# Token heads one half step earlier beside the expert blocks of a hybrid transformer kernel

**Trace summary.** The page is one execution under the profiler, slowest core; times in us unless marked ns, Lnnn a source line. Parts: engine busy times, 40 slices in busy tenths (PEclk is TensorE's granted clock), DMA queues, the critical chain, the costliest instruction groups (busy, mean ns, idle before and its releaser), DMA issues.

```text
span 1430.1 us, 17951 instructions
## 1 busy us (share of the span) xinstructions
PE 1286.3 (90%) x7040; PEld 960.6 (67%) x7040; DVE 733.2 (51%) x1695; ACT 419.8 (29%) x909; POOL 79.7 (6%) x69
## 2 busy tenths in 40 slices
PE   6889998998999989888788899989989999898888
PEld 5568574765766769666666775747657667796656
DVE  4543287695447456424433333886944474564241
ACT  3523020221232342424442321212212323514241
POOL 0000000000110120000000000000001101200000
PEclk9999999998999999999996899999989999999999
DMA  9100000000000000000000000000000000000000
GB/s 372 44 1 0 0 1 1 0 1 0 1 0 1 1 1 1 2 1 8 1 8 1 0 0 1 1 0 1 0 1 1 1 1 1 1 1 1 1 1 16
DMA packets 3411, 17.01 MB, mean 12 GB/s; under 512 B 256, under 2 KB 2304, under 8 KB 2816
## 3 DMA queue, kind: packets, MB, share of 16 engines
q1 hardware_dynamic: 2896, 14.12, 2.5%
q10 hardware_dynamic: 432, 1.75, 0.3%
HBM read 14.82 MB, written 1.05 MB: 11 GB/s over the span
## 4 chain that ended last, share of the span: by engine, by line
PE 59%; DVE 24%; ACT 8%; issue 7%; POOL 2%; DMA 0%; DVEq 0%; POOLq 0%; ACTq 0%
PE bank L654 54%; ACT scr L1247 4%; DVE scr L1722 3%; DVE scr L1739 3%; DVE scr L1738 3%; DVE scr L1721 3%; PE bank L671 2%; DVE scr L1664 1%; DVE scr L1706 1%; DVE scr L1654 1%; DVE negmax L1586 1%; DVE scr L1511 1%; PE bank L1058 1%; DVE stat L1503 1%; POOL rstd L2039 1%
## 5 line engine op out<-in xcount | busy, mean ns | idle before, releaser
L654 PE MATMUL bank<-pack,scr 128*128 128x512 f32 (+2 forms) x944 | 324.6, 492 | 17.6 <-DVE scr L1664 10.7
L654 PE MATMUL bank<-XnT,pack 128*128 128x256 f32 x1024 | 269.2, 406 | 22.4 <-DVE scr L1664 12.4
L654 PEld LDWEIGHTS bank<-pack,scr 128*128 128x128 f32 x944 | 177.8, 195 | 136.7 <-issue 97.4
L654 PE MATMUL bank<-scr,pack 128*128 128x256 f32 x944 | 237.8, 393 | 13.3 <-DVE scr L1664 9.3
L654 PEld LDWEIGHTS bank<-XnT,pack 128*128 128x128 f32 x1024 | 204.4, 204 | 62.5 <-DVE scr L1664 14.4
L654 PEld LDWEIGHTS bank<-scr,pack 128*128 128x128 f32 x944 | 184.3, 197 | 47.8 <-DVE scr L1664 12.7
L1664 DVE TENSOR_TENSOR scr<-bank,scr 128x256 f32<-128x256 f32 x112 | 47.2, 424 | 137.1 <-ACT scr L1296 135.3
L1296 ACT ACTIVATE scr<-bank 128x256 f32<-128x256 f32 x112 | 41.9, 383 | 235.7 <-PE bank L654 174.8
L1247 ACT ACTIVATE scr<-bank,negmax 128x256 f32<-128x256 f32 (+1 forms) x256 | 82.7, 444 | 95.7 <-DVE negmax L1586 95.6
L1225 ACT ACTIVATE scr<-bank 128x512 f32<-128x512 f32 (+7 forms) x112 | 50.9, 473 | 193.8 <-PE bank L671 100.8
L1496 DVE TENSOR_TENSOR X<-bank,X 128x512 f32<-128x512 f32 x32 | 22.1, 692 | 137.4 <-PE bank L654 137.4
(11 more groups left out here) (177 smaller groups left out, 1480.7 us busy)
## 6 DMA issues: line engine op xcount, KB each, us to landing
pack<-pack_dram SPq DMA_DIRECT2D x1, 6408.0 KB, 17.9
pack<-pack_dram SPq DMA_DIRECT2D x1, 2052.0 KB, 29.7
pack<-pack_dram SPq DMA_DIRECT2D x1, 1595.0 KB, 24.3
X<-x SPq DMA_DIRECT2D x4, 256.0 KB, 18.5
pack<-pack_dram SPq DMA_DIRECT2D x1, 1024.0 KB, 20.0
out_dram<-X SPq DMA_DIRECT2D x4, 256.0 KB, 2.1
pack<-pack_dram ACTq DMA_DIRECT2D x1, 911.5 KB, 7.2
pack<-pack_dram SPq DMA_DIRECT2D x1, 657.5 KB, 25.4
```

What stands on the lines that cost most here:

```text
L654: return pe.matmul(o, l, r, start=start, stop=stop, skip_group_check=True)
```

**Timings so far.**

- time, median of 3 (lowest, highest): 1429.94 us (1424.03, 1432.27)
- the profiled execution: its time, its span: 1431.87 us, 1430.1 us
- TensorE matmul busy: 1286.3 us, 90%
- VectorE busy: 733.2 us, 51%
- ScalarE busy: 419.8 us, 29%
- GpSimd busy: 79.7 us, 6%
- granted TensorE clock, mean: 0.961
- chain that ended last: PE 59%, DVE 24%, ACT 8%

**Reference program.**

```python
x = x + _L0_attn_a_ref(_layernorm(x), ...)      # attention over the sequence
x = x + _L0_ffn_ref(_layernorm(x), ...)         # experts, first time (k = 0)
x = x + _L0_attn_b_ref(_layernorm(x), ...)      # "token heads"
x = x + _L0_ffn_ref(_layernorm(x), ...)         # experts, second time (k = 1)
x = x + _L1_attn_a_ref(_layernorm(x), ...)      # delta rule, layer 1
...

def _L0_attn_b_ref(x, wq, wk, wv, wo, inv_freq):
    q = apply_rope((x @ wq.T).reshape(b, s, H, HD), inv_freq)      # 16 heads of 16
    k = apply_rope((x @ wk.T).reshape(b, s, H, HD), inv_freq)
    v = (x @ wv.T).reshape(b, s, H, HD)
    scores = jnp.einsum('bshd,bstd->bsht', q, k) / jnp.sqrt(jnp.float32(HD))
    weights = jax.nn.softmax(scores, axis=-1)                      # head against head, per token
    attn = jnp.einsum('bsht,bstd->bshd', weights, v).reshape(b, s, HIDDEN)
    return attn @ wo.T

def _L0_ffn_ref(...):                            # F = 896 hidden, 8 experts, top 2
    base1 = x @ W1.T; base3 = x @ W3.T
    for k in range(2):                           # the two chosen experts
        x1 = base1 + lora1; x3 = base3 + lora3   # the expert is a rank-32 addition
        x2 = jax.nn.silu(x1) * x3
        out = out + (x2 @ W2.T + lora2) * rw[:, k:k + 1]
```

**Patch.** In the second block with heads of a pair, the norm ahead of them (`norm_x` 2) moves in front of the mask spread. In every block with heads the transpose of the normalised tokens and the heads' input product move from step 1 to step 0, and the sixteen pieces from "step 1 to step 7" to "half step 1 to step 7", all but the last half a step ahead. In the last expert block `delta_log` moves from step 3 to half step 5, and `delta_g1` from step 5 to step 6.

```diff
@@ middle
             stage("spread_t", 1, a)
             stage("top_exp", 1, a)
+            stage("norm_x", 2, b)
             stage("spread", 1, a)
             stage("x_first", 1, (a, 0))
-            stage("norm_x", 2, b)
             stage("gates", 1, a)
             experts(stage, 1, a, token_heads(b))
@@ middle, last expert block
-                                  3: conv(a, 0) + [("delta_log", 0, a)], 4: conv(a, 1) + conv_silu(a, 0),
-                                  5: [("delta_g1", 0, a)] + conv(a, 2) + conv_silu(a, 1), 6: conv_silu(a, 2),
+                                  3: conv(a, 0), 4: conv(a, 1) + conv_silu(a, 0), "f5": [("delta_log", 0, a)],
+                                  5: conv(a, 2) + conv_silu(a, 1), 6: [("delta_g1", 0, a)] + conv_silu(a, 2),
@@ token_heads
-            beside = {"f1": [("norm_t", 2, s)], 1: [("heads_in", 0, s)]}
-            slots = [1, "f2", 2, 2, "f3", 3, "f4", 4, 4, "f5", 5, 5, "f6", 6, 6, 7]
+            beside = {"f0": [("norm_t", 2, s)], 0: [("heads_in", 0, s)]}
+            slots = ["f1", 1, "f2", 2, 2, "f3", 3, "f4", 4, 4, "f5", 5, 5, "f6", 6, 7]
```

**Forecast.** VectorE was taken to set the end of the expert blocks with heads. For two pairs, 2 x (2.3 + 0.3) + about 1 = 6 us more gave 1436 us, range 1423 to 1446 us.

**Outcome.** Run time went up by 0.88%.

The kernel after takes 1441.03 us (median of 5 runs, 1436.62 to 1445.51), the kernel before 1429.62 us in the same number of runs: a ratio of 1.0088 with a 95% interval of 1.0056 to 1.012, so slower by 0.9%. The profiled execution after took 1440.87 us, its span is 1439.1 us and the mean granted TensorE clock 0.953, against 0.961 before. VectorE is busy for 733.1 us, as before (733.2 us): no work was added. In the kernel before it is busy for 80 to 86% of the four blocks with heads (57.55 of the first block's 69.86 us), not near 100%; from the rotation to the end of the last piece of the first block, 180.12 to 235.44 us, it is 93%.

A forecast was written before the change was run, and what follows sets the result against it.

The forecast's parts named there:

- Order: First block of each pair: step 1's input product now follows the heads' product, so VectorE's first piece begins 2.3 us later.
- Clock: TensorE's 4 us wait in the first blocks may slow the heads' product behind it, some 1 us a block in the mean.
- Second blocks: Norm before the mask spread delays the rest 1.7 us; heads' product 2.3 us earlier, gate product takes that back: 0.3 us later.
- Pieces half a step ahead: Blocks with heads: the piece order only moves the wait for the exponential's result to the second half.
- Decay logarithm: Last expert block: moving it removes most of a 2.94 us TensorE wait and puts a like one a step later: nothing.
- The way to the other side: Earlier pieces remove half of TensorE's 5.3 us late waits in all four blocks: about 1419 us; faster was given 0.18.

**Why the prediction was right in direction and too small.**

The forecast was 6 us more, 1436 us in a range of 1423 to 1446 us. Measured were 11.4 us more, 1441.03 us: inside the range, at nearly twice the sum.

The main cause: in the first block of each pair the heads' transpose and input product were moved to step 0, in front of an input product that needs nothing from the norm. TensorE then waited 3.82 us for the norm with nothing to do, and VectorE's string of sixteen pieces, which sets the end of the block, began 5.32 us later in the first pair and 3.91 us later in the second. That move alone, put into the kernel before, brought it to 1440.33 us, a ratio of 1.0091; the changed kernel with the first blocks put back as they were took 1428.14 us, a ratio of 1.0. It costs in two ways, of which the forecast had one in its right size.

- **Order, forecast 2.3 us in each first block: right.** TensorE already waited for the norm by 0.37 us, so the heads' product could not start earlier, and the matmuls put behind it delayed the gate product that stands ahead of VectorE's first piece. With sixteen matmuls without use put into the wait (1438.17 us), so that only the order differed, the first piece came 14.79 us after the residual addition from which the block is counted (L1496), 2.35 us later than the 12.44 us of before (2.33 us in the second pair), and the block took 2.4 us longer (71.0 us, 68.6 us before in the mean of the two pairs).
- **Clock, forecast about 1 us in the sum: mis-sized.** This is the step that failed. It was put at "some 1 us a block in the mean", which is 2 us over the two blocks with the long wait, but the sum took about 1. The wait of 3.82 us brought TensorE to the lower of its two levels, 1.2 in place of 2.4 GHz: with the input product moved alone, the granted clock was 0.50 from 174 to 180 us, and the heads' product took 8.50 us in place of 5.43 us. In the changed kernel it took 7.89 and 6.95 us in the two pairs. The Trainium skill, "TensorE: Matmul & The Clock Gate", section "HAM oscillation — how this bites in real kernels", describes idle gaps between bursts of matmuls after which the next burst starts at the low clock; this trace agrees, with 7.89 us for the sixteen matmuls behind the wait, which took 5.43 us before. VectorE's first piece came 17.76 and 16.36 us after the residual addition, against 14.79 and 14.78 us with the matmuls in the wait: the clock cost 2.97 and 1.58 us, 4.6 us in the sum. With the input product moved alone it was 17.92 and 17.09 us, by the same comparison 5.4 us. The matmuls in the wait removed this cost, although they compute nothing: the granted clock stayed at 1.00, the heads' product took 5.43 us in both pairs, and the ratio fell from 1.0088 to 1.0045, with intervals that still meet.
- **The ends of the first blocks: not shown to belong to the change.** The whole first blocks were 3.2 us longer than with the matmuls in the wait (74.2 us against 71.0 us in the mean), and 0.9 us of that lie behind the last operation of VectorE's sixteen pieces. There the kernel before itself took 7.77 us in one pair and 5.17 us in the other.
- **Second blocks, forecast 0.3 us each: right in kind, the size stays open.** In the second block of a pair the norm was moved in front of the mask spread. It delayed the spread, and TensorE waited 1.96 us for it (0.18 us before); the heads' product came 1.46 us earlier (forecast 2.3 us), and the gate product ahead of the first piece, waiting for its late matmuls, took that back. The first piece came 0.94 and 0.62 us later, and the blocks grew by 1.48 and 0.68 us. With the input product of the first blocks moved alone, the second blocks were left as they were and took 76.83 and 78.97 us, so a growth of this size cannot be told from the variation. With the first blocks put back as they were, all that is left of the change measured 1.0 (0.9976 to 1.0025).
- **Pieces half a step ahead, forecast to move a wait and gain nothing: nearly right.** Moved alone they gave 1427.16 us, a ratio of 0.9977 (0.9956 to 0.9998), a gain of some 0.2% that is hardly clear of noise. The forecast called the wait one for the exponential's result. It is one of a gate product for the SiLU behind it: VectorE still waits 2.18 us for ScalarE's switch from the exponential back to the SiLU, now after the eighth piece in place of the fourth. The timelines of ScalarE and VectorE in the changed kernel show what the wait is made of (L1318 is the exponential, L1296 the SiLU, `ACT_TABLE_LOAD` the loading of ScalarE's function tables):

```profile
215.51 0.42 ACT L1318 ACTIVATE scr<-scr 128x256 f32<-128x256 f32 x1 [7.25 <-DVE scr L1726]
215.94 1.28 ACT L1296 ACT_TABLE_LOAD   x1
217.24 0.66 ACT L1296 ACTIVATE scr<-bank 128x256 f32<-128x256 f32 x2
...
217.65 0.42 DVE L1664 TENSOR_TENSOR scr<-bank,scr 128x256 f32<-128x256 f32 x1 [2.18 <-ACT scr L1296]
```

- The Trainium skill, "ScalarE: Activation LUTs", section "What ACT_TABLE_LOAD costs", puts such a load at about 1283 ns and a drain of about 1380 ns beside it. The load agrees (1.28 us); the next function starts 0.02 us after it and the load 0.01 us after the exponential, so here no drain shows beside the load, and the measurement decides: the switch costs the load alone.
- **Decay logarithm (`delta_log`, moved from step 3 to half step 5), forecast to move a wait and cost nothing: the wait moved as forecast.** The long wait of TensorE in the last expert block was 2.94 us with 0.93 us behind it, and is 0.93 us with 3.23 us behind it; the twelve matmuls after the long one are slow in both kernels (4.42 us and 4.36 us). No run changed this alone.
- **The way to the other side, half of TensorE's waits near the end of the block gone, did not come.** These waits went from 5.3 us in three to 4.5 us in one, but the block ends when VectorE has made its last product, and VectorE began late and did the same work: 49.65 us from the start of the first piece to the last operation of the sixteenth, before and after.

Of the 5 us that the forecast sum lacks, the clock term explains 3.6 to 4.4 us (4.6 or 5.4 us in place of 1). The rest is no more than what untouched stretches vary by, and the measured loss itself is known only as 0.56 to 1.2%, which is 8 to 17 us. The forecast gave the same time a chance of 0.42 and a slower kernel 0.40; a loss came, and it is clear of noise.

What stays open: what the clock costs in timed runs (half of the loss by the ratios, a quarter by the medians), and why the same wait cost 1.58 us of clock in one pair and 2.97 us in the other.

**What to carry to other kernels.**

Independent matmuls in front of a wait are worth keeping there: when the input of the next stage is not ready, moving that stage ahead of them starts nothing earlier, and they then delay whoever waits for them. Read the wait in front of the operation that is to be moved (here 0.37 us): if the engine waits there already, the move only makes the wait longer. And price a new idle gap of TensorE twice, once as order and once as the slower matmuls behind it: here 2.3 us, and 1.6 to 3.1 us, for a wait of 3.82 us. In this kernel, matmuls without use in the wait took away the second cost and left the first.

**What the runs showed of the hardware.**

The same wait of 3.82 us cost a different amount of clock each time: the sixteen matmuls of the heads' product behind it took 7.89 and 6.95 us in an execution of the changed kernel, and 8.50 and 7.22 us in one of the kernel with the input product moved alone, against 5.43 us undisturbed. Sixteen matmuls put into the wait (3.62 us) brought the product to 5.43 us in both pairs, at a granted clock of 1.00.

Lengths that no change touched go with the granted clock too. The last expert block of the first pair, left as it was, took 111.61 us in the kernel before, where the clock over it was 0.95 in the mean, and 108.94 us in the kernel with the pieces moved alone, where it was 0.98.
